# A graph layer on one core: all edge transfers of a body ahead of its two stores, and a ring of four one-hot tiles

## The diff under test

SyncE now issues the eight edge transfers that it has in a body in one go, ahead of the store of the odd block and the store of the even block that follow; before, four stood ahead of each of the two stores. The loop is rotated by one store for that. The tile oh_m has four places instead of two, and VectorE may be four windows ahead of TensorE.

```diff
--- before.py
+++ after.py
@@ -170,6 +170,7 @@
             w_in_sb = sb1("w_in_sb", [P, H], F32)
             b_in_sb = sb1("b_in_sb", [P, H], F32)
             BC = GP * CH
+            HOTS = 4
             GRP = 4
             NGRP = BC // GRP
             iota_p = sb1("iota_p", [P, 1], F32)
@@ -210,7 +211,7 @@
             vsum = sb1("vsum", [P, 1], F32)
             vtotal = sb1("vtotal", [P, 1], F32)
             oh_s = sb1("oh_s", [P, 2, BC, P], F16)
-            oh_m = sb1("oh_m", [P, 2, CH, MW], F16)
+            oh_m = sb1("oh_m", [P, HOTS, CH, MW], F16)
             piece = sb1("piece", [P, 2, NB, P], F16)
             fill = sb1("fill", [P, WIDE], F32)
             junk = sb1("junk", [P, ROWLEN], F32)
@@ -308,23 +309,27 @@
 
                 for slot in range(2):
                     sp.sem_inc(at_stored[slot], 16)
+                def fetch_next(b, par, landed, count):
+
+                    hold(sp, ed_in[par], 16 * GBODY // 2 * landed)
+                    fetch(b + 2, par, 0, count)
+
                 fetch(0, 0, 0, GBODY // 2)
                 fetch(1, 1, 0, GBODY // 2)
-                with sp.Fori(0, BODIES // 2 - 1) as i:
-                    for par in range(2):
-                        b = 2 * i + par
-                        hold(sp, ed_in[par], 16 * GBODY // 2 * (i + 1))
-                        fetch(b + 2, par, 0, GBODY // 4)
+                fetch_next(0, 0, 1, GBODY // 2)
+                store_and_clear(0, 0)
+                with sp.Fori(0, BODIES // 2 - 2) as i:
+                    for par in (1, 0):
+                        b = 2 * i + 2 - par
+                        fetch_next(b, par, i + 2 - par, GBODY // 2)
+                        store_and_clear(2 * b - 1, 1)
                         store_and_clear(2 * b, 0)
-                        fetch(b + 2, par, GBODY // 4, GBODY // 4)
-                        store_and_clear(2 * b + 1, 1)
-                for par in range(2):
-                    b = BODIES - 2 + par
-                    if par == 0:
-                        sp.wait_ge(ed_in[0], 16 * GBODY // 2 * (BODIES // 2))
-                        fetch(BODIES, 0, 0, LASTG)
+                for b in range(BODIES - 3, BODIES):
+                    if b < BODIES - 1:
+                        fetch_next(b, b % 2, b // 2 + 1, GBODY // 2 if b + 2 < BODIES else LASTG)
+                    store_and_clear(2 * b - 1, 1)
                     store_and_clear(2 * b, 0)
-                    store_and_clear(2 * b + 1, 1)
+                store_and_clear(2 * BODIES - 1, 1)
                 store(NB - 1, 0)
                 for slot in range(2):
                     sp.wait_ge(at_stored[slot], 16 * (BODIES + 2 - slot))
@@ -589,10 +594,10 @@
                     dve.drain()
 
                 def one_hots(n, gi, par):
-                    dve.wait_ge(win_done, n + 3)
+                    dve.wait_ge(win_done, n + 5 - HOTS)
                     for c in range(CH):
                         s = gi * CH + c
-                        last = nc.vector.tensor_scalar(oh_m[:, gi % 2, c], iota_m[:], key_m[:, par, s:s + 1], None,
+                        last = nc.vector.tensor_scalar(oh_m[:, gi % HOTS, c], iota_m[:], key_m[:, par, s:s + 1], None,
                                                        ALU.is_equal)
                     last.then_inc(hot_m_ready, 1)
 
@@ -693,7 +698,7 @@
                     hold(pe, hot_m_ready, n + 1)
                     hold(pe, win_evac, n + 1)
                     for c in range(CH):
-                        last = nc.tensor.matmul(bank[gi % 4][:, 0:MW], oh_s[:, half, gi * CH + c], oh_m[:, gi % 2, c],
+                        last = nc.tensor.matmul(bank[gi % 4][:, 0:MW], oh_s[:, half, gi * CH + c], oh_m[:, gi % HOTS, c],
                                                 start=(c == 0), stop=(c == CH - 1))
                     last.then_inc(win_done, 1)
```

## The computation

```python
h = jnp.maximum(_layernorm(x), 0.0)              # 3125 nodes, 128 inputs
deg = jnp.clip(segment_sum(ones, dst), 1.0)      # 103125 edges, sorted by dst
h = h @ W_in + b_in                              # 256 wide
for l in range(3):
    agg = segment_sum(h[src], dst, num_segments=N) / deg
    logits = concatenate([h, agg]) @ router_W[l] + router_b[l]
    # top 2 of 8 experts (4 weak, 4 strong), gated sum, confidence
    h = h + conf * moe
return x + h @ W_out + b_out
```

## Baseline

| what | value |
| --- | --- |
| median of 3 runs | 1755.94 us |
| the profiled execution: its time, its span | 1755.95 us, 1754.3 us |
| TensorE busy | 1358.4 us (77%) |
| VectorE busy | 1003.4 us (57%) |
| ScalarE busy | 871.5 us (50%) |
| MATMUL of the windows, L696, 980 times | 214.5 us, mean 353 ns |
| oh_m one-hots, L595, 980 times | 245.3 us, mean 321 ns (overlapping ends) |
| at_scratch<-piece, 25 transfers of 800 KB | 3.5 us from issue to landing |
| slot_inputs<-fill, 24 transfers of 1161 KB | 9.1 us from issue to landing |

### One profiled run, no edit

One profiled execution on the slowest core, in us unless ns is written; L12 is line 12 of the kernel. 1 busy time (PEld: TensorE's weight loads), 2 busy tenths in 40 slices (PEclk: granted clock), 3 DMA queues, 4 the chain that ended last, 5 costly groups with the idle time before them and its releaser, 6 DMA issues. The chain is left out here.

```text
span 1754.3 us, 43309 instructions
## 1 busy us (share of the span) xinstructions
PE 1358.4 (77%) x7959; PEld 1058.7 (60%) x7959; DVE 1003.4 (57%) x4120; ACT 871.5 (50%) x1963; POOL 517.6 (30%) x675
## 2 busy tenths in 40 slices
PE   3986877868669994699479998369589999369926
PEld 2853333333357773599467776359577777359924
DVE  6466777767626664566344666456453666456634
ACT  1255665646546761366236665236445766136601
POOL 6231212110022322533331233253331323253322
PEclk9998898989879997899659999798857999799955
DMA  2005554535646651422545563343454655242255
GB/s 63 5 4 141 141 141 130 146 100 149 191 163 200 205 183 58 121 88 80 129 87 179 193 209 127 82 137 90 121 115 138 209 195 171 68 142 81 83 122 113
DMA packets 140458, 223.70 MB, mean 128 GB/s; under 512 B 32585, under 2 KB 107361, under 8 KB 140362
## 3 DMA queue, kind: packets, MB, share of 16 engines
q1 hardware_dynamic: 108378, 167.00, 32.5%
q0 software_dynamic: 31984, 55.64, 11.6%
HBM read 130.47 MB, written 94.08 MB: 128 GB/s over the span
## 5 line engine op out<-in xcount | busy, mean ns | idle before, releaser
L1678 PE MATMUL bank<-h_parts,shared 128*128 128x512 f32 x1875 | 485.7, 407 | 28.2 <-ACT shared L1306 28.2
L1678 PEld LDWEIGHTS bank<-h_parts,shared 128*128 128x128 f32 x1875 | 341.6, 191 | 92.1 <-issue 28.4
L696 PE MATMUL bank<-oh_m,oh_s 128*128 128x400 f16 x980 | 214.5, 353 | 79.3 <-DVE oh_m L595 67.2
L595 DVE TENSOR_SCALAR oh_m<-iota_m,key_m 128x400 f16<-128x400 f16 x980 | 245.3, 321 | 50.8 <-PE bank L696 43.8
L1281 POOL DMA_INDIRECT token_results<-stage,dest x180 | 180.0, 1000 | 306.4 <-DVE stage L1582 141.8
L1262 POOL DMA_INDIRECT slot_inputs<-phase_buffer,slot_now x150 | 150.5, 1003 | 383.6 <-DVEq L1506 270.9
L1306 ACT ACTIVATE shared<-at_in_sb 128x640 fp32r<-128x640 f16 x375 | 242.6, 725 | 3.5 <-issue 1.6
L696 PEld LDWEIGHTS bank<-oh_m,oh_s 128*128 128x128 f16 x980 | 86.9, 100 | 190.5 <-issue 151.4
L477 ACT ACTIVATE piece<-bank 128x400 f16<-128x400 f32 x196 | 99.0, 505 | 138.7 <-PE bank L696 136.4
L1705 PE MATMUL bank<-identf,hT 128*128 128x128 f32 x360 | 69.4, 296 | 123.4 <-ACT hT L1376 73.3
L490 ACT ACTIVATE oh_s<-bank 128x512 f16<-128x512 f32 x250 | 143.4, 597 | 2.5 <-PE bank L710 2.2
(11 more groups left out here) (198 smaller groups left out, 2527.4 us busy)
## 6 DMA issues: line engine op xcount, KB each, us to landing
at_in_sb<-at_scratch SPq DMA_DIRECT2D x75, 800.0 KB, 4.7
slot_inputs<-fill SPq DMA_DIRECT2D x24, 1161.0 KB, 9.1
phase_buffer<-slot_inputs SPq DMA_DIRECT2D x96, 258.0 KB, 2.8
at_scratch<-piece SPq DMA_DIRECT2D x25, 800.0 KB, 3.5
stage<-in_pieces SPq DMA_DIRECT2D x60, 256.0 KB
phase_buffer<-token_results SPq DMA_DIRECT2D x48, 128.0 KB, 2.5
phase_buffer<-token_results POOLq DMA_DIRECT2D x48, 128.0 KB, 3.2
y_got<-token_results SPq DMA_DIRECT2D x24, 128.0 KB, 2.5
```

The costliest lines, as they stand in the source:

```text
L595: last = nc.vector.tensor_scalar(oh_m[:, gi % 2, c], iota_m[:], key_m[:, par, s:s + 1], None, ALU.is_equal)
L696: last = nc.tensor.matmul(bank[gi % 4][:, 0:MW], oh_s[:, half, gi * CH + c], oh_m[:, gi % 2, c], start=(c == 0), stop=(c == CH - 1))
L1678: last = nc.tensor.matmul(bank[u][:, 0:2 * H], at_r[:, slot, s, :], h_parts[:, s].rearrange("p k f -> p (k f)"), start=(a + s == 0), stop= ...
```

## Timing with the edit

Faster: a run takes 4.3% less time than it did.

| | median | lowest to highest | ratio to before, 95% interval |
| --- | --- | --- | --- |
| before | 1754.0 us (4 runs) | 1751.59 to 1756.0 | |
| after | 1677.65 us (4 runs) | 1676.67 to 1680.93 | 0.9569 [0.9547, 0.959] |

The change takes 76.35 us off.

What follows compares the result with a forecast made beforehand. The prediction took the first stage to be bound by a recurring wait for late-issued edge transfers. Gaining 5.4 us in each of some ten bodies (54 us), less 2 us for the late store, gave about 1704 us, range 1688 to 1724 us.

Steps and rivals of the forecast that it cites:

- the one that the prediction named: First stage: second four edge transfers of a body, issued only behind a store, make VectorE wait 42.4 us in ten times.
- the sum: First stage: 5.4 us gained in each of some ten bodies, 54 us, less 2 us for the late odd store.
- what the larger ring hides: TensorE's wait for one-hots: four places hide only 0.8 us a body, since VectorE also waits for TensorE's degree matmuls.
- the slow matmuls behind the wait: TensorE's first windows after the gap are slow, 1.82 us for five matmuls; 0.7 us more gained a body.
- The term for the wait itself: VectorE's idle time before the keys, 3.89 us a body, goes once all eight transfers are issued half a body earlier.
- The price of the late odd store: SyncE's queue: odd store some 3 us later, costing 0 to 0.5 us a body, 2 us in all.
- The path to a slower kernel: Late store holds ScalarE's evacuation and the windows, 7 us lost, about 1772 us; chance of slower by over 0.3%: 0.02.
- Ten bodies: First stage: the gain of 5.4 us was counted in some ten bodies.
- The later stages: The stages after the first, which ends at about 480 us, should not change.

## Afterwards

### Why the prediction was wrong

The main cause of the outcome, 76.35 us less, is the one that the prediction named: before the change SyncE issued the second four edge transfers of each body only behind the store of the even block, and they landed after VectorE wanted them. VectorE waited 42.4 us in ten bodies for them, and TensorE stood still behind it. With the new order alone, and the one-hot ring as before, the kernel took 1698.9 us against 1754.05 us, and no wait of VectorE for edges was left. The direction and this mechanism were right. The step that failed is the sum: 5.4 us gained in each of ten bodies, less 2 us, was forecast, and the body got 7.57 us shorter (30.66 to 23.09 us). Two terms were sized too small: what the larger ring hides (0.8 us a body, measured 1.90 us) and the slow matmuls behind the wait (0.7 us a body, measured 1.5 to 2.2 us). The term for the wait itself, 3.89 us, was nearly right: with the new order alone TensorE was idle for 4.18 us less in a body.

- The ring was taken to hide 0.8 us a body, because VectorE's wait for the degree matmuls would keep it from getting ahead. It brought 1.90 us a body once the edges came in time: with the new order and two places a body took 24.99 us, and in the body looked at TensorE waited 1.61 us behind the keys; with four places a body took 23.09 us. VectorE does wait for the degrees (21.8 us in all), as argued. But behind it VectorE makes five windows of one-hots without a pause, 5.94 us from the first of them to the keys (247.57 to 253.51), where with two places it waited for TensorE in between and took 6.65 us (257.03 to 263.68). With four places it began the keys 0.59 us ahead of TensorE's first window of the body, with two 0.35 us behind it; this is 0.94 us of lead. Over eight bodies, TensorE's wait for one-hots fell from 16.5 to 7.2 us with the four places, 1.16 us a body. The other 0.74 us a body is busy time of TensorE (174.00 to 168.11 us in all), for as many matmuls at a granted clock of 0.99 instead of 0.97. Alone, with the old order, the ring brought only 8.4 us, since VectorE then waited longer for the edges (53.9 us instead of 42.4).
- The slow windows behind the wait were put at 0.7 us a body. In the traces, TensorE's granted clock fell to 0.50 during its 5.79 us of idling; from the first window behind it to the third took 5.19 us then and 3.20 us in the kernel with the new order alone, where the clock stayed at 1.00, so 2.0 us. With the wait kept and TensorE given 32 unread matmuls in it, the kernel took 1740.88 us against 1754.12 us, and a body 1.55 us less; the four of its eight bodies in which the clock stayed at 1.00 were some 2.2 us shorter. By busy time, the same matmuls took TensorE 1.49 us less in a body with the new order alone (185.90 to 174.00 us in eight bodies, at 0.97 instead of 0.89). So the clock is worth 1.5 to 2.2 us of the 5.67 us that the order brings in a body. I had compared one window's 1.82 us with its 1.01 us and called that nearly the whole; the matmuls behind it ran slow as well, and the loop waited for them. The Trainium skill, page "TensorE: Matmul & The Clock Gate", section "HAM oscillation — how this bites in real kernels", describes the pattern: a wait for DMA in each turn of a loop lets the clock drop, and each turn starts cold. By that rule the trace agrees, with 0.50 behind the 5.79 us wait before, and a mean of 1.00 in five of the first six of the eight bodies after (0.93 in the other).
- The price of the late odd store was put at 2 us in all. The store is late as forecast: it comes 15.95 us after the even one, behind 12.10 us of issues. ScalarE waited for it 10.8 us in seven times. With the eight transfers split again into four and four, half a body earlier than before the change, this wait was 0.9 us and the kernel took 1672.29 us, 5.4 us less than the kernel after. So the term is some 5 us, too small in the forecast, but it lies on the other side of the balance. The path to a slower kernel, where this wait eats the gain, did not come about.
- Ten bodies was right for the DMA wait. The later stages did not change, as forecast: from the last store of piece to the end took 1280.4 us before (1754.3 - 473.92) and 1280.8 us after (1677.0 - 396.20).

By the bodies, 7.57 us is 5.67 us for the order and 1.90 us for the ring. Eight of them make 60.6 us, and the bodies at either end of the stage the rest of the 77.7 us.

### What to carry to other kernels

A wait inside a loop costs more than its length: look at the granted clock behind it, and count every matmul until the clock is back. Where a queue's program order puts a transfer behind a store that has to wait for its data, move the issue half a turn ahead, but in pieces small enough that the store is not late in its turn. A deeper ring is worth little while something else sets the turn (8.4 us here) and much more once that is gone (21.3 us), so parts of a change shouldn't be priced alone.

### What the runs showed of the hardware that was not expected

GpSimd's issue of an edge transfer can last for as long as VectorE runs one-hots without a pause. All issues of GpSimd over the same eight bodies (shortest, median and longest in ns), of the kernel after:

```profile
L430 POOL DMA_DIRECT2D ed<-in_edges x57: 544/547/7352, 154.0 to 317.3; - x57
```

and of the run with the new order and the old ring:

```profile
L430 POOL DMA_DIRECT2D ed<-in_edges x56: 544/544/662, 168.5 to 328.9; - x56
```

The mean went from 567 to 1384 ns, but the median did not move: in the kernel after, seven issues, at most one in a body, took 6.62 to 7.35 us, and all others under 0.67 us. The longest, and VectorE beside it:

```profile
259.52 9.43 DVE L600 TENSOR_SCALAR oh_m<-iota_m,key_m 128x400 f16<-128x400 f16 x40
```

```profile
261.71 7.35 POOL L430 DMA_DIRECT2D ed<-in_edges  x1 [0.58 <-issue]
```

VectorE makes forty one-hots without a pause, and the issue ends 0.12 us behind the last of them, at 269.06 us. So it is with all seven: each ends 0.12 us behind the last one-hot of such a stretch. With the ring of four and the old order six issues took over 1 us (1.54 to 6.50 us); in both kernels with two places none took over 0.73 us. Not every issue beside such a stretch is long: the one before, at 260.46 us, took 0.66 us. Here it cost nothing that shows, since GpSimd issues these transfers a body ahead and VectorE never waits for edges, but a tighter schedule would feel it. The Trainium skill, page "SBUF — State Buffer", section "Who interferes with whom", says that a VectorE instruction in a mode that uses two ports and GpSimd exclude each other for its whole length, and that tensor_scalar can be in such a mode. By that rule the trace agrees in that the issue ends only when VectorE stops, but one one-hot takes some 0.32 us (mean 317 ns), and this issue lasted over about thirty of them. That the shared ports are the mechanism here was not tested.
